# Layer statistics once behind the edge loop instead of inside its steps, and a table stored node by node

## The edit

The six statistics columns in each node block are gone, so a block is 280 columns wide and not 286. The second chunk's steps no longer run `bn_stats`; behind the loop, 50 `bn_stats` (five turns of ten) run over all blocks. The router's weights are no longer centred (their column means are not taken off); instead their column sums `wg_sum` are kept, and mean times column sum is put back into `own` ahead of the loop and taken off behind it, in two passes over 50 x 24 columns each. The table is stored node by node, so that the rows of a partition lie 128 rows apart in `tab_d`; the indices of the router's gathers are then plain node numbers, and the six instructions that recomputed them are gone. The rest of the diff renames NX to DX in addresses.

```diff
-    NX = DX + 6
...
-        tab_d = dram("tab_d", (P * NBP, ROW))
+        tab_d = dram("tab_d", (NBP * P, ROW))
...
-        big = sb("big", [P, NBP * NX + SORT_AREA])
-        nodes = big[:, 0:NBP * NX]
-        nodes3 = nodes.rearrange("p (n c) -> p n c", c=NX)
-        node_stats = nodes3[:, :, DX:NX]
-        o = NBP * NX
+        big = sb("big", [P, NBP * DX + SORT_AREA])
+        nodes = big[:, 0:NBP * DX]
+        nodes3 = nodes.rearrange("p (n c) -> p n c", c=DX)
+        o = NBP * DX
...
+        nmr = sb("nmr", [P, NBP])
...
+        wg_sum = sb("wg_sum", [P, ROW])
...
             sp.wait_ge(table_ready, 1)
-            sp.dma_start(tab_d.rearrange("(p n) f -> p n f", p=P), table[:, :, :]).then_inc(table_stored, 16)
+            sp.dma_start(tab_d.rearrange("(n p) f -> p n f", p=P), table[:, :, :]).then_inc(table_stored, 16)
...
             nc.scalar.activation(brow[0:1, 0, D:DX], bank(6)[0:1, KC * ROW:(KC + 1) * ROW], ACT.Copy)
+            nc.scalar.activation(wg_sum[:, :], bank(6)[:, (KC + 1) * ROW:(KC + 2) * ROW], ACT.Copy)
             nc.scalar.activation(wt[:, :, DX:WX], wg[:, :, :], ACT.Copy).then_inc(wt_copied, 1)
...
             pe.wait_ge(wg_ready, 1)
-            for m in range(KC):
-                last = nc.tensor.matmul(bank(6)[:, 0:ROW], ones[:, :], wg[:, m, :], start=(m == 0), stop=(m == KC - 1))
-            last.then_inc(wg_summed, 1)
-            pe.wait_ge(wg_ready, 2)
             for k in range(KC):
                 for m in range(KC):
                     nc.tensor.matmul(bank(6)[:, k * ROW:(k + 1) * ROW], wraw[:, m, k * P:(k + 1) * P], wg[:, m, :],
                                      start=(m == 0), stop=(m == KC - 1))
             for m in range(KC):
-                last = nc.tensor.matmul(bank(6)[0:1, KC * ROW:(KC + 1) * ROW], bcol[:, m:m + 1], wg[:, m, :], start=(m == 0), stop=(m == KC - 1))
+                nc.tensor.matmul(bank(6)[0:1, KC * ROW:(KC + 1) * ROW], bcol[:, m:m + 1], wg[:, m, :], start=(m == 0), stop=(m == KC - 1))
+            for m in range(KC):
+                last = nc.tensor.matmul(bank(6)[:, (KC + 1) * ROW:(KC + 2) * ROW], ones[:, :], wg[:, m, :],
+                                        start=(m == 0), stop=(m == KC - 1))
             last.then_inc(wt_turned, 1)
...
-                dve.wait_ge(stats_in, C_STEPS[1] + 1)
+                PER = 10
+                with dve.Fori(0, NBP // PER) as i:
+                    for b in range(PER):
+                        V.bn_stats(stats[:, bass.ds(i * PER + b, 1), :].rearrange("p o s -> p (o s)"),
+                                   nodes[:, bass.ds((i * PER + b) * DX, D)]).then_inc(stats_in, 1)
+                dve.wait_ge(stats_in, NBP)
                 for b in range(NBP):
-                    last = V.bn_aggr(mv[:, b, :], node_stats[:, b, :])
+                    last = V.bn_aggr(mv[:, b, :], stats[:, b, :])
                 done(last)
                 done(V.tensor_scalar_add(mv[:, :, 1], mv[:, :, 1], EPS))
                 dve.sem_inc(var_ready, 1)
...
-            def centre_weights():
-                dve.wait_ge(wg_summed, 1)
-                V.scalar_tensor_tensor(out=wg[:, :, :], in0=bank(6)[:, 0:ROW].unsqueeze(1).to_broadcast([P, KC, ROW]), scalar=-1.0 / D,
-                                       in1=wg[:, :, :], op0=ALU.mult, op1=ALU.add).then_inc(wg_ready, 1)
...
-                if at == 23:
-                    centre_weights()
...
+            done(V.scalar_tensor_tensor(out=nmr[:, :], in0=mv[:, :, 0], scalar=-1.0, in1=rstd[:, :], op0=ALU.mult, op1=ALU.mult))
...
                 V.tensor_scalar_min(head_i[:, 0:1], head_i[:, 0:1], N - 1)
-                done(V.tensor_scalar_min(edge_idx[:, :], edge_idx[:, :], N - 1))
-                for at, low in ((head_i[:, 0:1], head_i[:, 1:2]), (edge_idx[:, :], starts[:, 0:TG].bitcast(I32))):
-                    done(V.tensor_scalar(low, at, P - 1, None, ALU.bitwise_and))
-                    done(V.tensor_scalar(at, at, LOW_BITS, None, ALU.logical_shift_right))
-                    done(V.scalar_tensor_tensor(out=at, in0=low, scalar=float(NBP), in1=at, op0=ALU.mult, op1=ALU.add))
+                V.tensor_scalar_min(edge_idx[:, :], edge_idx[:, :], N - 1)
...
-            nodes_at, last_col = [None], [None]
-
-            def block_stats(k):
-                dve.wait_ge(step_added, k + 1)
-                V.bn_stats(nodes[:, bass.ds(last_col[0] + DX, 6)], nodes[:, bass.ds(last_col[0], D)]).then_inc(stats_in, 1)
+            nodes_at = [None]
 
             def add_step(k):
...
                 col = nodes_at[k - load_start(k)]
-                if k > STEP_FROM[1]:
-                    dve.wait_ge(stats_in, k - STEP_FROM[1] + 1)
                 V.tensor_tensor(nodes[:, bass.ds(col, DX)], nodes[:, bass.ds(col, DX)], ps_step[k % PRING], ALU.add).then_inc(step_added, 1)
-                last_col[0] = col
...
+            def over_nodes(a):
+                return a.unsqueeze(1).to_broadcast([P, NBP, ROW])
+
             own = nodes3[:, :, D:DX]
+            shift = mid[:, 0:NBP * ROW].rearrange("p (n f) -> p n f", f=ROW)
             dve.wait_ge(h_copied, UNITS)
             done(V.tensor_copy(ps_iota, iota_c[:, :]))
-            V.bn_stats(node_stats[:, NB, :], nodes3[:, NB, 0:D]).then_inc(stats_in, 1)
+            done(V.tensor_tensor(shift, over_features(nmr[:, :]), over_nodes(wg_sum[:, :]), ALU.mult))
+            done(V.tensor_tensor(own, own, shift, ALU.subtract))
             done(V.tensor_tensor(own, own, over_features(std[:, :]), ALU.mult))
 
             for k in range(STEPS):
...
-                if k - PRING > STEP_FROM[1]:
-                    block_stats(k - PRING - 1)
                 spread(k)
                 if k >= PRING:
                     add_step(k - PRING)
             for k in range(STEPS - PRING, STEPS):
-                block_stats(k - 1)
                 add_step(k)
-            block_stats(STEPS - 1)
+            dve.wait_ge(step_added, STEPS)
             layer_stats()
 
+            done(V.tensor_tensor(table[:, :, :], over_features(mv[:, :, 0]), over_nodes(wg_sum[:, :]), ALU.mult))
+            done(V.tensor_tensor(table[:, :, :], own, table[:, :, :], ALU.subtract))
             dve.wait_ge(std_ready, 1)
             done(V.reciprocal(rstd[:, :], std[:, :]))
-            V.tensor_tensor(table[:, :, :], own, over_features(rstd[:, :]), ALU.mult).then_inc(table_ready, 1)
+            V.tensor_tensor(table[:, :, :], table[:, :, :], over_features(rstd[:, :]), ALU.mult).then_inc(table_ready, 1)
```

More of the change, by code:

```diff
@@ L181, in gnn_ffn_kernel @@
         o += STEPS
-        assert o <= NBP * NX + SORT_AREA
-        area = [NBP * NX]
+        assert o <= NBP * DX + SORT_AREA
+        area = [NBP * DX]
         def over(*shape):
@@ L222, in gnn_ffn_kernel @@
         gate = over(EXP, NB)
-        assert area[0] <= NBP * NX + SORT_AREA
+        assert area[0] <= NBP * DX + SORT_AREA
         gathered = sb("gathered", [P, RING, WIN, DX])
@@ L339, in gnn_ffn_kernel @@
         xT_stored = [s("xT_stored0"), s("xT_stored1")]
-        wg_ready, wg_summed = s("wg_ready"), s("wg_summed")
+        wg_ready = s("wg_ready")
         table_ready, table_stored, ends_ready = s("table_ready"), s("table_stored"), s("ends_ready")
@@ L570, in store_final @@
                 sp.dma_start(out[bass.ds(q * 2 * P, 2 * P), :].rearrange("(t p) c -> p t c", p=P),
-                             nodes[:, bass.ds(q * 2 * NX, 2 * NX)].rearrange("p (t c) -> p t c", t=2)[:, :, 0:D]).then_inc(fin_out, 16)
+                             nodes[:, bass.ds(q * 2 * DX, 2 * DX)].rearrange("p (t c) -> p t c", t=2)[:, :, 0:D]).then_inc(fin_out, 16)
             for j in range(FR):
@@ L583, in _ @@
             sp.wait_ge(fin_step, (2 * PAIRS + 1) * EXP)
-            sp.dma_start(out[(NB - 1) * P:N, :], nodes[0:TAIL, (NB - 1) * NX:(NB - 1) * NX + D]).then_inc(fin_out, 16)
+            sp.dma_start(out[(NB - 1) * P:N, :], nodes[0:TAIL, (NB - 1) * DX:(NB - 1) * DX + D]).then_inc(fin_out, 16)
             sp.wait_ge(fin_out, 16 * (PAIRS + 1))
@@ L589, in _ @@
         def _(pool):
-            nc.gpsimd.memset(nodes[:, (NB - 1) * NX:NBP * NX], 0.0).then_inc(consts, 1)
+            nc.gpsimd.memset(nodes[:, (NB - 1) * DX:NBP * DX], 0.0).then_inc(consts, 1)
             nc.gpsimd.memset(ident[:, :], 0.0).then_inc(consts, 1)
@@ L621, in normalise @@
                     b = 2 * u + t
-                    last = nc.gpsimd.tensor_scalar(xn[:, par, t * D:(t + 1) * D], nodes[:, b * NX:b * NX + D],
+                    last = nc.gpsimd.tensor_scalar(xn[:, par, t * D:(t + 1) * D], nodes[:, b * DX:b * DX + D],
                                                    mv[:, b, 0:1], rstd[:, b:b + 1], ALU.subtract, ALU.mult)
@@ L1193, in lay_steps @@
                     V.tensor_scalar(block_base[:, k], tab[:, 0:b - a], float(P), None, ALU.mult)
-                    done(V.tensor_scalar(node_tab[:, k], tab[64:65, 0:b - a], float(NX), None, ALU.mult))
```

(18 more changed lines are left out.)

## The computation

```python
edge_index = stack([src, dst])
h = einsum('nd,od->no', layernorm(x), W) + b
x = x + segment_sum(h[dst], src)                     # 200000 edges

xn = layernorm(x)                                    # statistics of the finished sum
g = (xn @ W_gat).reshape(M, 4, 4)
a_src, a_dst = (g * att_src).sum(-1), (g * att_dst).sum(-1)
e = leaky_relu(a_src[src2] + a_dst[dst2], 0.2)
alpha = softmax of e over the edges of each dst2     # 131072 edges + 6250 loops
scores = layernorm(segment_sum(g[src2] * alpha, dst2) + b_gat).mean over heads
w = softmax(top 2 of scores)
out = x + sum over experts of gate * (gelu(xn @ W1[e] + b1[e]) @ W2[e] + b2[e])
```

## The kernel as it stood

| what | us |
|---|---|
| median of 3 runs | 3832.2 (3831.67 to 3833.71) |
| the profiled execution, its own time | 3831.67 |
| its span in the profile | 3829.9 |
| edge loop, first gather to last statistics | 210.3 to 2270.8 |
| first gather from the table | 2279.9 |
| POOL busy | 2734.8 (71%) |
| PE busy | 2486.5 (65%) |
| DVE busy | 2100.5 (55%) |
| ACT busy | 1210.4 (32%) |

### One profiled run, no edit

One profiled execution on the slowest core, in us unless ns is written; L12 is line 12 of the kernel. 1 busy time (PEld: TensorE's weight loads), 2 busy tenths in 40 slices (PEclk: granted clock), 3 DMA queues, 4 the chain that ended last, 5 costly groups with the idle time before them and its releaser, 6 DMA issues.

```text
span 3829.9 us, 49664 instructions
## 1 busy us (share of the span) xinstructions
PE 2486.5 (65%) x8325; PEld 1518.3 (40%) x8325; DVE 2100.5 (55%) x5722; ACT 1210.4 (32%) x3766; POOL 2734.8 (71%) x2767
## 2 busy tenths in 40 slices
PE   3767777676667767666766668767656767666620
PEld 2434444444444444444444435434333434333310
DVE  8767777776666667666667653322222222323139
ACT  4354444444333343433434313222122222212210
POOL 3467777777777777777777767777777777777740
PEclk8888888888888787888788878988888889888865
DMA  4133333344444444444444443222222222222227
GB/s 157 44 100 106 107 105 107 104 110 111 111 112 113 112 110 112 112 111 112 111 113 112 123 117 80 49 45 43 39 43 39 47 41 49 39 43 43 39 81 269
DMA packets 183665, 346.90 MB, mean 91 GB/s; under 512 B 50188, under 2 KB 116037, under 8 KB 183472
## 3 DMA queue, kind: packets, MB, share of 16 engines
q0 software_dynamic: 111232, 238.27, 26.5%
q1 hardware_dynamic: 70976, 105.31, 7.7%
q10 hardware_dynamic: 1264, 1.11, 0.1%
HBM read 284.26 MB, written 60.26 MB: 90 GB/s over the span
## 4 chain that ended last, share of the span: by engine, by line
POOL 46%; DMA 22%; issue 19%; DVE 4%; SPq 4%; PE 2%; ACT 1%; DVEq 0%; POOLq 0%; ACTq 0%
POOL big L664 27%; DMA gathered<-h_d,big 22%; POOL gathered L649 19%; SPq L495 4%; POOL big L678 1%; PE ps L898 1%; DVE big L1623 1%; ACT junk L710 1%; DVE big L1091 1%; PE ps L977 0%; DVE big L1092 0%; DVE big L1081 0%; DVE big L1082 0%; PE ps L887 0%; DVE stats L1239 0%
## 5 line engine op out<-in xcount | busy, mean ns | idle before, releaser
L649 POOL DMA_INDIRECT gathered<-h_d,big x1564 | 1579.4, 1010 | 488.3 <-issue 322.9
L977 PE MATMUL ps<-gathered,mid 128*128 x3512 | 1316.9, 514 | 613.1 <-SPq L492 397.6
L664 POOL DMA_INDIRECT big<-tab_d,big x1080 | 1028.1, 952 | 329.1 <-issue 329.1
L977 PEld LDWEIGHTS ps<-gathered,mid 128*128 128x128 f32 x3512 | 747.2, 235 | 994.4 <-issue 857.5
L1015 PE MATMUL ps<-late,weights 128*128 128x512 f32 (+1 forms) x832 | 410.3, 644 | 399.2 <-ACT gathered L833 391.3
L1361 DVE TENSOR_TENSOR big<-big,ps 128x280 f32 x878 | 388.4, 442 | 511.4 <-PE ps L977 496.4
L790 ACT ACTIVATE oh_hi<-digit_axis,big 128x64 bf16<-128x64 f32 x1024 | 349.3, 341 | 667.2 <-PE ps L983 666.1
L1477 DVE COPY big<-edge_idx 128x30 int32 x33 | 6.3, 190 | 795.0 <-DMA big<-tab_d,big 795.0
L1338 DVE SCALAR_TENSOR_TENSOR mid<-ps,big,step_rows 128x256 f32<-128x256 f32 x878 | 415.0, 473 | 8.8 <-ACT step_rows L785 0.5
L1024 PE MATMUL ps<-weights,gathered 128*128 128x256 f32 x1568 | 390.8, 392 | 39.1 <-ACT gathered L833 39.1
L1015 PEld LDWEIGHTS ps<-late,weights 128*128 128x128 f32 x832 | 166.4, 215 | 619.4 <-ACT gathered L833 421.7
(11 more groups left out here) (289 smaller groups left out, 1896.2 us busy)
## 6 DMA issues: line engine op xcount, KB each, us to landing
gathered<-h_d,big POOLq DMA_INDIRECT x1564, 2.8
y_d<-mid SPq DMA_DIRECT2D x48, 512.0 KB, 2.8
big<-tab_d,big POOLq DMA_INDIRECT x1080, 2.4
weights<-y_d SPq DMA_DIRECT2D x16, 1024.0 KB, 8.2
sums_d<-big SPq DMA_DIRECT2D x36, 360.0 KB, 2.4
gathered<-y_d SPq DMA_DIRECT2D x8, 1024.0 KB, 8.4
h_d<-gathered SPq DMA_DIRECT2D x25, 280.0 KB, 2.2
xT_d<-gathered SPq DMA_DIRECT2D x25, 256.0 KB, 2.1
```

The lines of the kernel that those rows point to most:

```text
L649: nc.gpsimd.indirect_dma_start(gathered[:, n % RING, t, :], None, h_d[:, :], bass.IndirectOffsetOnAxis(ap=tile_cols[c][:, at:at + 1], axis ...
L664: nc.gpsimd.indirect_dma_start(edge_ring[:, g, q, :], None, tab_d[:, :], bass.IndirectOffsetOnAxis(ap=gat_slot[:, g, q:q + 1], axis=0)).th ...
L977: last = nc.tensor.matmul(ps_step[k % PRING], onehot[:, k % RING, t, :], flat[:, bass.ds(slot + t * DX, DX)], start=(t == 0), stop=(t == W ...
```

## Measured

Run time went up by 0.62%.

The changed kernel takes 3855.5 us in the median (3848.3 to 3868.4, 6 runs) against 3832.3 us before: a ratio of 1.0062, 95% interval 1.0052 to 1.0074, so 20 to 28 us slower. The profiled execution took 3862.1 us and spans 3860.3 us. The forecast was 3870 us with a range of 3855 to 3888, whose lower end the result meets by half a microsecond.

The account below looks back on a forecast made before the run. The prediction took GpSimd's serial row gathers to bound the loop, expecting about 0 there; the serial tail's 21 + 1 + 2.8 - 1 + 14 gave +38 us, so 3870 us, range 3855 to 3888 us.

Parts of the forecast that it names:

- The loop gives nothing back: Neighbour-sum loop: removing 580 statistics instructions (247.9 us) from VectorE gains about 0, as they lie beside GpSimd's gather chain.
- strongest counter-case: Loop's second part: lighter VectorE brings gathers from 1.293 to 1.25 us, giving back about 46 us; chance of faster 0.06.
- Statistics behind the loop: Serial stretch behind the loop: 50 added statistics instructions of 0.41 us cost about 21 us.
- the loop's turns: Behind the neighbour-sum loop: turns of the added statistics instructions' own loop cost some 1 us.
- what goes: Behind the loop: the last 0.43 us statistics instruction and a short wait for the one before go, saving 1 us.
- Two passes over the table, +2.8 us: Behind the loop: two more passes over the 1200-column table at 1.41 us each add 2.8 us.
- The passes ahead of the loop: Ahead of the loop: two added passes of about 1.4 us end before the first gathered rows land.
- The store, +14 us: Table store behind the loop: 6400 pieces of 96 bytes, 35 ns for each of an engine's 400, cost 14 us.
- What follows is only shifted: After the table's store: 1080 gathers that GpSimd also bounds are only shifted.

## Afterwards

### Why the direction was right and the size too large

The changed kernel is 23.2 us slower (3832.3 to 3855.5 us; forecast 3870). The main cause is the stretch in series behind the edge loop. There GpSimd, which bounds the stages on both sides of it, waits for the table: 14.06 us before the change and 36.78 us after. Of the 22.7 us more, 15.7 belong to the 50 statistics instructions now run there, 2.5 to the two added passes over the table, and 4.4 to the store in 96-byte pieces, each measured in a kernel with that part alone exchanged. They sum to 22.6 us. The direction had its reason, the loop that gives nothing back, and was no luck. The size was less good: 38 us were forecast for the 23, two terms were too large and both in the same direction, and the range holds the result by half a microsecond.

**The loop gives nothing back: right.** The forecast said that 247.9 us of statistics inside the loop lie beside GpSimd's chain of gathers and don't stretch a gather. With the statistics left out altogether the kernel took 0.9995 of the time before (0.9986 to 1.0005), and GpSimd still had 0.30 us between gathers of 1015 ns in the mean. VectorE's saved time turned up as its own wait for TensorE's result before each step's add (511.4 us before, 814.7 us after). The forecast's strongest counter-case, gathers of the second part closing up from 1.293 to 1.25 us for 46 us, fell: 1052 gathers in 1360 us before, 1047 after, 1049 with no statistics.

The 46 us exist, but other instructions cost them. Timeline of the kernel before at the end of the loop, where a gather starts inside a statistics instruction and isn't lengthened:

```profile
2263.51 0.43 DVE L1347 BATCH_NORM_STATS2 big<-big  x1
2263.63 0.94 POOL L649 DMA_INDIRECT gathered<-h_d,big  x1 [0.30 <-SPq L497]
```

In that trace 254 gathers started inside a statistics instruction and took 0.94 to 0.96 us. The 353 that started inside one of the sort's minima or maxima took 1216 ns in the mean instead of 946, 95 us in all, 43.5 of them among the last 1064 gathers. These are nearly all of the 43 ns a gather by which 1.293 exceeds 1.25, and the change left the sort where it was.

The Trainium skill, "SBUF — State Buffer", section "SBUF: two separate sides", says that VectorE and GpSimd share one port pair, held for a whole instruction by a VectorE instruction in a two-port mode, or with two SBUF inputs against a GpSimd operation that reads SBUF. By that rule a statistics instruction, with its one SBUF input, leaves the gathers alone, and the trace agrees with the numbers above. A gather reads its row numbers from SBUF, so two SBUF inputs should hold it up: with each statistics instruction replaced by a maximum of two SBUF operands of about the same length, the kernel took 0.06 to 0.25% more, and a gather that started 0.05 us into such a maximum took 1.20 us. The trace agrees there too, but for the size: the gathers ended 0.82 us behind the end of the maximum, and not a whole 0.95 us.

**Statistics behind the loop: the term was mis-sized, and this is one of the two steps that failed.** It was put at 50 x 0.41 = 21 us and 1 us for the loop's turns, less 1 us for what goes. The 50 took 16.41 us: they start 0.33 us apart, though each lasts 0.41, so the next one starts before the one before has ended. With what goes, the kernel's wait grew by 15.7 us. The number was to be had in the trace before the change, where 16 of them in a row ahead of the loop show up as one line of the timeline:

```profile
19.83 5.32 DVE L1239 BATCH_NORM_STATS2 stats<-big 128x6 f32<-128x256 f32 x16
```

5.32 / 16 = 0.33 us. The mean duration of one instruction was multiplied where the distance between starts was wanted. The turns of the loop cost nothing visible.

**Two passes over the table, +2.8 us: right**, 2.5 us measured; the first of them runs while ScalarE takes the square root, which used to be waited for. The passes ahead of the loop were put at nothing, since they end before the first gathered rows land. They do, but one of them runs when the first gather starts, and that gather took 1.79 us instead of 1.17; timeline before, then after:

```profile
210.28 1.17 POOL L649 DMA_INDIRECT gathered<-h_d,big  x1 [12.14 <-DMA h_d<-gathered]
```

```profile
208.16 1.41 DVE L1363 TENSOR_TENSOR big<-big,mid 128x1200 f32<-128x1200 f32 x1
...
208.82 1.79 POOL L649 DMA_INDIRECT gathered<-h_d,big  x1 [12.10 <-DMA h_d<-gathered]
```

The first product of a step began 5.2 us behind the first gather's start (208.82 to 214.01 us) where it was 4.5 us (210.28 to 214.76 us). So these passes cost some 0.6 us, a small miss.

**The store, +14 us: mis-sized, the second step that failed.** 35 ns for a piece was half of what a row of 1 KB had taken, and those rows had shared the DMA engines with other loads: from 5 to 30 us they moved 345 GB/s in the mean, so that row showed the price of bytes and not of pieces. Issue to landing went from 2.9 to 7.2 us, 4.3 us more; the wait of the first gather shrank by 4.4 us with the old store put back. With 400 pieces for each DMA engine, 7.2 us bound a piece at 18 ns, half the estimate. The page counts the pieces, 6400 more packets under 512 bytes; before, then after:

```profile
DMA packets 183665, 346.90 MB, mean 91 GB/s; under 512 B 50188, under 2 KB 116037, under 8 KB 183472
```

```profile
DMA packets 189927, 346.82 MB, mean 90 GB/s; under 512 B 56588, under 2 KB 122437, under 8 KB 189744
```

and the DMA view around the store, in 40 slices, first 2276 to 2281 us before, then 2300 to 2310 us after, shows the rates, 384 to 422 GB/s against some 130 (the higher rates at the end of the second line are those of the next store, which began before this one had landed):

```profile
GB/s 0 0 0 0 0 0 0 0 0 0 0 0 192 384 422 422 384 422 384 422 422 384 422 422 230 0 0 0 0 0 0 0 0 0 0 0 0 0 0 0
```

```profile
GB/s 0 0 0 0 0 0 0 0 0 0 94 147 134 131 132 130 131 130 131 124 132 130 132 129 130 114 104 90 77 111 173 164 172 238 385 402 426 164 0 0
```

The Trainium skill, "DMA: Bandwidth & Descriptors", section "Specifications", puts the least transfer that runs at line rate at 512 bytes. The trace agrees in direction: 96-byte pieces ran at a third of the rate of 4.8 KB pieces.

**What follows is only shifted: right.** The 1080 gathers from the table span 1356 us before (2281.1 to 3637.1) and 1357 us after (2310.4 to 3667.8), so the new order of rows in the table changed nothing there that can be told from the 1358 us with the old order put back.

### What to carry to other kernels

Work beside a bounding engine is free as long as it lies outside that engine's chain and doesn't lengthen its instructions; both can be read from the trace, the second by looking at what runs when one of them starts. The same work, or a tenth of it, placed in the gap between two stages that this engine bounds costs its full length: look for the wait of the bounding engine between stages and count what lies in it. Price a run of short instructions by the distance between their starts, not by the duration of one. A DMA of small pieces between stages is best priced by a row of small pieces, if the trace has one, and not by scaling a row that was bound by its bytes.

### What the runs showed of the hardware

Fifty statistics instructions over 256 columns, each shown as 0.41 to 0.43 us, complete one each 0.33 us. A store of 6400 pieces of 96 bytes landed in 7.2 us, where 128 pieces with the same bytes took 2.9 us.

A gather on GpSimd took 0.95 us beside statistics and beside adds with one operand in PSUM. One that started inside a minimum or maximum of two SBUF operands ended 0.82 us behind the end of that instruction, so up to 0.25 us late for instructions of 0.43 us and up to 0.6 us for those of 0.75 us. Two operands are not the only such case: of the 11 gathers that started inside a `tensor_scalar` instruction on the sort's data in the trace before, 6 took over 1.00 us.

The edge loop took 2054.6 us in one profile and 2061.5 to 2065.3 us in the six others, with and without the statistics. The gathers that nothing lengthened took 946 ns in the median in the first, 949 in five of the others and 947 in the one with the maxima. Over 1564 gathers 3 ns are 4.7 us of the step; nothing here explains these nanoseconds.
